# A routed layer with a quantised feed-forward block: work on GpSimd, VectorE, ScalarE and the DMA queues is divided and ordered anew

### Which function is being tuned?

```python
def xattn(h, token_ids, Wg, Wu, Wd):          # all three are ctx
    expert_ids = jnp.minimum(jnp.clip(token_ids, 0, 12499) // 3125, 3)
    for e in range(4):
        g = silu(einsum('bsd,fd->bsf', h, Wg[e]))
        u = einsum('bsd,fd->bsf', h, Wu[e])
        y = einsum('bsf,df->bsd', g * u, Wd[e])
        out = where((expert_ids == e)[..., None], y, out)

def bit_linear(x, w, b):
    scale_x = 127.0 / clip(max(abs(x), axis=-1), 1e-5)
    x_dq = clip(round(x * scale_x), -128, 127) / scale_x
    gamma_w = clip(mean(abs(w)), 1e-5)
    w_dq = clip(round(w / gamma_w), -1, 1) * gamma_w
    return x_dq @ w_dq.T + b

x = x + xattn(layernorm(x), token_ids, ctx, ctx, ctx)
h = layernorm(x)
x = x + bit_linear(silu(bit_linear(h, gate_w, gate_b)) * bit_linear(h, val_w, val_b), out_w, out_b)
```

### What was edited?

The edits are these. The three fp16 constant matrices leave the table of constants and get a DMA of their own, issued by ScalarE. The value matrix is loaded without a wait for the second gather; biases wait for the fourth gather, and the output matrix for the sixth instead of the fourth. GpSimd issues five gathers before its first reciprocal root. All four blocks of the output matrix are rounded by ScalarE (sign) and VectorE (compare). The orders of ScalarE, VectorE and TensorE in the first half are changed. TensorE's register loads stand together, with 4 filler products behind them instead of 17 among and behind them. At the end the seventh output product writes to another bank, and the second half of the last hidden tile is rounded by ScalarE instead of GpSimd.

```diff
--- before.py
+++ after.py
@@ -45,13 +45,10 @@
 UNIT = ROW + 1
 IOTA8 = UNIT + COLS
 TOK = IOTA8 + TILES
-UPPER = TOK + TILES
-ONES = UPPER + P // 2
-IOTA = ONES + P // 2
-TABLE = IOTA + P // 2
-
-
-def build(nc, x, ids, consts, eyes, ctx_t, gate_t, val_t, out_t, gate_b, val_b, out_b, out):
+TABLE = TOK + TILES
+
+
+def build(nc, x, ids, consts, pairs16, eyes, ctx_t, gate_t, val_t, out_t, gate_b, val_b, out_b, out):
     with ExitStack() as stack:
         def sb(name, shape, dt):
             return stack.enter_context(nc.sbuf_tensor(name, shape, dt))
@@ -62,11 +59,11 @@
 
         ids_sb = sb("ids_sb", [P, TILES], I32)
         consts_sb = sb("consts_sb", [P, TABLE], F32)
+        pairs_sb = sb("pairs_sb", [P, 3 * P], F16)
         eyes_sb = sb("eyes_sb", [P, 2 * P], F32)
-        upper = consts_sb[:, UPPER:ONES].bitcast(F16)
-        ones16 = consts_sb[:, ONES:IOTA].bitcast(F16)
-        iota16 = consts_sb[:, IOTA:TABLE].bitcast(F16)
-        any16 = consts_sb[:, UPPER:TABLE].bitcast(F16)
+        upper = pairs_sb[:, 0:P]
+        ones16 = pairs_sb[:, P:2 * P]
+        iota16 = pairs_sb[:, 2 * P:3 * P]
         tokens = consts_sb[:, TOK:TOK + TILES].bitcast(I32)
         ident = eyes_sb[:, 0:P]
         eye16 = eyes_sb[:, P:P + P // 2].bitcast(F16)
@@ -174,9 +171,11 @@
         qt_ps = bank[7][:, 0:256].bitcast(F16).rearrange("p (j k t) -> p j k t", j=2, k=KD)
         ct_ps = bank[7][:, 256:384].bitcast(BF16).rearrange("p (j t) -> p j t", j=2)
         o_ps = bank[6][:, 0:D]
+        next_o_ps = bank[3][:, 0:D]
 
         ids_in = sem("ids_in")
         consts_in = sem("consts_in")
+        pairs_in = sem("pairs_in")
         eyes_in = sem("eyes_in")
         x_in = [sem(f"x_in{t}") for t in range(TILES)]
         ctx_in = [sem(f"ctx_in{i}") for i in range(2)]
@@ -213,7 +212,6 @@
         gamma_made = sem("gamma_made")
         side_made = sem("side_made")
         w_q_made = sem("w_q_made")
-        w_out_made = sem("w_out_made")
         bias_scaled = sem("bias_scaled")
         bias_chain = sem("bias_chain")
         bias_parts = sem("bias_parts")
@@ -287,13 +285,13 @@
             sp.dma_start(eyes_sb[:, :], eyes).then_inc(eyes_in, 16)
             for i in range(2):
                 sp.dma_start(ctx_sb[:, 2 * i:2 * i + 2, :, :], ctx_t[:, 2 * i:2 * i + 2, :, :]).then_inc(ctx_in[i], 16)
-            sp.wait_ge(x_in[1], 16)
             load_weights(1, 0)
             load_weights(1, 1)
+            sp.wait_ge(x_in[3], 16)
             sp.dma_start(bias_sb[0:P // 2, :], gate_b).then_inc(bias_in, 16)
             sp.dma_start(bias_sb[P // 2:P, :], val_b).then_inc(bias_in, 16)
             sp.dma_start(out_b_sb[:, :], out_b.partition_broadcast(P)).then_inc(out_b_in, 16)
-            sp.wait_ge(x_in[3], 16)
+            sp.wait_ge(x_in[5], 16)
             load_weights(2, 0)
             load_weights(2, 1)
 
@@ -380,23 +378,11 @@
                 pool.wait_ge(coef_chain, c + 4)
                 pool.tensor_copy(groups[:, :, :, 5:6], spread(scale_r2, 1)).then_inc(coef_made, 1)
 
-            def quantise_out(c):
-                part = slice(c * 512, (c + 1) * 512)
-                pool.wait_ge(gamma_made, 9)
-                pool.tensor_scalar(side[:, 2, part], w_sb[:, 2, part], half[:, 2:3], None,
-                                   ALU.is_gt).then_inc(w_out_made, 1)
-                pool.tensor_scalar(w_q[:, 2, part], w_sb[:, 2, part], neg_half[:, 2:3], None,
-                                   ALU.is_lt).then_inc(w_out_made, 1)
-                pool.wait_ge(w_out_made, 3 * c + 2)
-                pool.tensor_tensor(w_q[:, 2, part], w_q[:, 2, part], side[:, 2, part],
-                                   ALU.subtract).then_inc(w_out_made, 1)
-
             pool.wait_ge(token_made, 1)
-            for t in range(4):
+            for t in range(5):
                 gather(t)
             pool.wait_ge(made, 5)
             make_rstd(0, var_eps, rstd, var_ready, rstd_made)
-            gather(4)
             gather(5)
             make_rstd(1, var_eps, rstd, var_ready, rstd_made)
             gather(6)
@@ -404,8 +390,6 @@
             make_rstd(2, var_eps, rstd, var_ready, rstd_made)
             make_rstd(3, var_eps, rstd, var_ready, rstd_made)
             split_bias()
-            quantise_out(0)
-            quantise_out(1)
             pool.wait_ge(out_b_in, 16)
             make_rstd2(0)
             make_rstd2(1)
@@ -418,13 +402,10 @@
             make_x1b(0)
             make_x1b(1)
             for j in range(TILES):
-                pool.wait_ge(scale_h_made, j + 1)
                 if j < LAST:
+                    pool.wait_ge(scale_h_made, j + 1)
                     pool.tensor_scalar(hid[:, j % 2, :], hid[:, j % 2, :], scale_h[:, j:j + 1], LIFT,
                                        ALU.mult, ALU.add).then_inc(hid_rounded, 1)
-                else:
-                    pool.tensor_scalar(hid[:, 1, 512:HIDDEN], hid[:, 1, 512:HIDDEN], scale_h[:, LAST:TILES], LIFT,
-                                       ALU.mult, ALU.add).then_inc(last_rounded[1], 1)
                 if j == 1:
                     coefficients(2)
                     coefficients(3)
@@ -437,6 +418,7 @@
 
         @block.scalar
         def _(act):
+            act.dma_start(pairs_sb[:, :], pairs16).then_inc(pairs_in, 16)
             nc.scalar.preload_act_table(ACT.Silu)
 
             def copy_ht(b):
@@ -499,39 +481,40 @@
             sum_weights(0, 1)
             find_side(0, 0)
             find_side(0, 1)
+            sum_weights(1, 0)
+            sum_weights(1, 1)
             norm1_odd(0)
             copy_ht(0)
-            sum_weights(1, 0)
-            sum_weights(1, 1)
+            find_side(1, 0)
             norm1_odd(1)
             silu(0)
             copy_ht(1)
-            find_side(1, 0)
             find_side(1, 1)
-            copy_gt(0)
             norm1_odd(2)
             silu(1)
+            copy_gt(0)
             copy_ht(2)
             norm1_odd(3)
+            sum_weights(2, 0)
             copy_gt(1)
             copy_ht(3)
-            sum_weights(2, 0)
+            sum_weights(2, 1)
             silu(2)
-            sum_weights(2, 1)
             silu(3)
-            copy_gt(2)
             silu(4)
+            find_side(2, 0)
             find_side(2, 1)
             act.wait_ge(made, 9)
+            copy_gt(2)
+            silu(5)
             norm2_odd(0)
-            silu(5)
             round_h2(0)
             round_h2(1)
             norm2_odd(1)
             copy_gt(3)
+            copy_qt(0)
             round_h2(2)
             round_h2(3)
-            copy_qt(0)
             copy_qt(1)
 
             for j in range(TILES + 1):
@@ -558,6 +541,9 @@
                 if j == 2:
                     for t in range(4, TILES):
                         round_h2(t)
+            act.wait_ge(scale_h_made, TILES)
+            act.activation(hid[:, 1, 512:HIDDEN], hid[:, 1, 512:HIDDEN], ACT.Identity, scale=scale_h[:, LAST:TILES],
+                           bias=lift[:, :]).then_inc(last_rounded[1], 1)
             act.wait_ge(last_hidt_done, 1)
             act.wait_ge(o_done, TILES - 2)
             act.activation(hid_t[:, 1, 0:KH // 2, :], last_hidt_ps[0], ACT.Identity,
@@ -587,7 +573,7 @@
 
             def quantise(i, c):
                 part = slice(c * 512, (c + 1) * 512)
-                dve.wait_ge(side_made, 2 * i + c // 2 + 1 if i < 2 else 5)
+                dve.wait_ge(side_made, 2 * i + c // 2 + 1)
                 dve.scalar_tensor_tensor(w_q[:, i, part], w_sb[:, i, part], neg_half[:, i:i + 1],
                                          side[:, i, part], ALU.is_lt, ALU.min).then_inc(w_q_made, 1)
 
@@ -616,6 +602,7 @@
             dve.tensor_tensor(in_tile[:, :, :], wide(tile_of[:, :].unsqueeze(2), [P, TILES, TILES]),
                               wide(consts_sb[:, IOTA8:IOTA8 + TILES].unsqueeze(1), [P, TILES, TILES]),
                               ALU.is_equal).then_inc(route, 1)
+            dve.wait_ge(pairs_in, 16)
             for j in range(TILES):
                 dve.tensor_scalar(in_row[:, j, :], iota16, row_of[:, j:j + 1], tokens[:, j:j + 1],
                                   ALU.is_equal, ALU.mult).then_inc(in_row_made, 1)
@@ -718,12 +705,22 @@
             def norm2_even(b):
                 norm_even(b, mean_var2, rstd2, shift2, rstd2_made, shift2_made, h2_even_made)
 
+            quantise(0, 1)
             stats1(0)
-            quantise(0, 1)
+            quantise(0, 2)
             norm1_even(0)
-            quantise(0, 2)
             stats1(1)
+            make_gamma(1)
+            norm1_even(1)
             quantise(0, 3)
+            stats1(2)
+            make_gu(0)
+            norm1_even(2)
+            quantise(1, 0)
+            stats1(3)
+            make_gu(1)
+            norm1_even(3)
+            quantise(1, 1)
             edge = [dve.value_load(edge_tile[0:1, i:i + 1], min_val=0, max_val=TILES - 1) for i in range(E - 1)]
 
             def add_y(m):
```

(66 more changed lines are left out.)

### Where does the old version spend its time?

How to read it: one execution, slowest core, us unless ns; L and a number is a source line. 1 busy time by engine, 2 the same in 40 slices (tenths; PEclk the granted TensorE clock), 3 DMA queues, 4 the chain that set the end, 5 groups by cost and what they waited for, 6 DMA issues and landing times.

```text
span 110.0 us, 1446 instructions
## 1 busy us (share of the span) xinstructions
PE 73.0 (66%) x414; PEld 44.1 (40%) x414; DVE 68.6 (62%) x202; ACT 51.2 (47%) x80; POOL 54.3 (49%) x93
## 2 busy tenths in 40 slices
PE   0253779669499999600329582959599999994530
PEld 0132114547369988400217231214256545443420
DVE  0385777124795668601643875999986799799510
ACT  4045620594869614000373316268785873675200
POOL 7007668700420008999155045334885757953750
PEclk9999999999999999997555898599999999999997
DMA  2896469971000000100000000000001010111021
GB/s 34 240 365 262 101 165 306 226 311 46 0 0 6 0 0 1 6 1 0 0 3 0 0 6 3 0 0 0 0 3 48 0 54 0 48 48 48 21 75 48
DMA packets 3455, 6.81 MB, mean 62 GB/s; under 512 B 1528, under 2 KB 1912, under 8 KB 3448
## 3 DMA queue, kind: packets, MB, share of 16 engines
q1 hardware_dynamic: 2680, 4.63, 13.4%
q0 software_dynamic: 768, 2.10, 6.6%
HBM read 5.65 MB, written 1.05 MB: 61 GB/s over the span
## 4 chain that ended last, share of the span: by engine, by line
PE 34%; DVE 24%; ACT 12%; POOL 10%; issue 9%; DMA 5%; SPq 1%; POOLq 1%; ACTq 0%; DVEq 0%
PE bank L909 7%; PE bank L855 7%; PE bank L955 6%; DVE hid L788 6%; DMA w_sb<-gate_t 5%; DVE hid_max L798 5%; ACT w_abs L466 3%; POOL w_q L388 3%; POOL side L386 3%; PE bank L980 3%; PE bank L885 2%; POOL w_q L391 2%; PE bank L959 2%; ACT side L472 2%; PE bank L865 2%
## 5 line engine op out<-in xcount | busy, mean ns | idle before, releaser
L955 PE MATMUL bank<-w_q,qt 128*128 128x512 bf16 x64 | 17.8, 403 | 5.8 <-DVE hid L788 4.7
L544 ACT ACTIVATE gate_act<-bank,deq 128x512 f32<-128x512 f32 x16 | 10.9, 691 | 11.4 <-PE bank L959 11.2
L788 DVE SCALAR_TENSOR_TENSOR hid<-bank,deq,gate_act 128x512 f32<-128x512 f32 x16 | 11.7, 746 | 4.3 <-ACT gate_act L544 4.3
L334 POOL TENSOR_TENSOR rstd<-var_eps,minus_half 128x2 f32<-128x2 f32 x8 | 6.6, 833 | 14.6 <-DVE var_eps L675 14.5
L423 POOL TENSOR_SCALAR hid<-hid,scale_h 128x1024 f32<-128x1024 f32 x7 | 8.0, 1147 | 11.1 <-DVE scale_h L803 11.1
L320 POOL DMA_INDIRECT x_sb<-x,token_at x8 | 8.0, 998 | 8.0 <-DVE token_at L626 6.1
L909 PE MATMUL bank<-ctx_sb,gt 128*128 x32 | 9.5, 450 | 3.6 <-ACT gt L460 3.6
L478 ACT ACTIVATE h<-x_sb,shift,rstd 128x256 f32<-128x256 f32 x8 | 4.6, 592 | 12.8 <-DVE shift L679 12.8
L955 PEld LDWEIGHTS bank<-w_q,qt 128*128 128x128 bf16 x64 | 5.8, 101 | 11.9 <-DVE hid L788 5.4
L798 DVE TENSOR_REDUCE hid_max<-hid 128x1 f32<-128x1024 f32 (+1 forms) x8 | 9.2, 1154 | 0.3
L327 POOL DMA_INDIRECT out<-result,token_at x8 | 8.1, 1007 | 2.7 <-DVE result L794 1.7
(11 more groups left out here) (118 smaller groups left out, 146.5 us busy)
## 6 DMA issues: line engine op xcount, KB each, us to landing
w_sb<-gate_t SPq DMA_DIRECT2D x2, 512.0 KB, 5.6
ctx_sb<-ctx_t SPq DMA_DIRECT2D x2, 512.0 KB, 7.6
w_sb<-val_t SPq DMA_DIRECT2D x2, 512.0 KB, 4.8
w_sb<-out_t SPq DMA_DIRECT2D x2, 512.0 KB, 8.9
consts_sb<-table SPq DMA_DIRECT2D x1, 130.0 KB, 2.9
eyes_sb<-eyes SPq DMA_DIRECT2D x1, 128.0 KB, 5.9
x_sb<-x,token_at POOLq DMA_INDIRECT x8, 5.5
out_b_sb<-out_b SPq DMA_DIRECT2D x1, 128.0 KB, 7.5
```

The lines of the kernel that those rows point to most:

```text
L544: act.activation(gate_act[:, j % 2, c * 512:(c + 1) * 512], gv_ps[2 * c], ACT.Silu, scale=deq[:, j, 0:1]).then_inc(gate_made, 1)
L788: dve.scalar_tensor_tensor(hid[:, j % 2, part], gv_ps[2 * c + 1], deq[:, j, 1:2], gate_act[:, j % 2, part], ALU.mult, ALU.mult).then_inc(h ...
L955: pe.matmul(gv_ps[2 * c + i], qt[:, j, k, :], gate_val[i][:, k, c * 512:(c + 1) * 512], start=(k == 0), stop=False)
```

### How fast was the old version?

| | us |
|---|---|
| median of 3 runs | 113.1 (111.08 to 114.25) |
| the profiled execution's own time | 111.83 |
| its span in the profile | 110.0 |
| TensorE matmul busy | 73.0 |
| VectorE busy | 68.6 |
| GpSimd busy | 54.3 |
| ScalarE busy | 51.2 |

### What did the forecast say?

The prediction saw a chain of waits handed from engine to engine, GpSimd's two output-weight blocks the largest place touched. Gains of 4.8 + 0.5 + 3 + 1 = 9.3 us off 113.1 gave 103.8 us, range 100.0 to 108.5.

### What happened to the run time?

Faster: a run takes 10.2% less time than it did.

The change makes the kernel faster: 100.32 us, the median of 4 runs (100.05 to 100.89), against 112.84 us for the kernel before (4 runs, 111.08 to 114.25). The ratio is 0.898, 95% interval 0.885 to 0.910. Some runs lie over 1.5% above the quickest of their kernel; the ratios and intervals in this document leave these slow runs out, while medians and ranges count all runs. The profiled executions took 111.83 us before and 100.89 us after, with spans of 110.0 and 99.1 us, so the two traces cover 10.9 of the 12.5 us between the medians. The rest is that the profiled execution of before was one of its quicker ones, and that of after the slowest of its four.

A forecast was written before the change was run, and what follows sets the result against it.

The forecast's parts named there:

- Roots: Second normalisation's reciprocal roots, behind GpSimd's two output-weight blocks: without these they move from 51.2 to about 46.4, 4.8 us gained.
- The middle orders: Around the second normalisation: silu 5 no longer stands behind it, which may give another 0.5 us.
- Gathers: Sixth gather, read at 27.14 with the third matrix in flight: expected near 20 us with that matrix behind it; 3 us taken.
- The end: Seventh output's 2.33 us wait for a bank and GpSimd's 0.97 us last rounding: a second bank and ScalarE give 1 us.
- strongest rival: Early second matrix delays first gathers about 6 us and takes the gathers' 3 us: 112.8 us, no gain; within 2% 0.06.

### Why was the prediction right, and where it was not?

**The main cause.** The kernel before let its second normalisation stand behind unrelated work: GpSimd rounded half of the output matrix (8.65 us, 42.54 to 51.19) ahead of the reciprocal roots, while the variances were ready at 44.82. With the two blocks only moved a few lines down in the kernel before, and nothing else changed, the kernel took 106.65 us instead of 112.86 (104.5 to 106.89 against 111.55 to 115.98): 6.2 of the 12.5 us. In its trace the wait of the roots fell from 6.37 to 0.15 us, and in the trace of after it is 0.14 us.

**The forecast** was 9.3 us gained from 113.1, or 103.8 us, with a range of 100.0 to 108.5; measured were 12.5 us and 100.3, just inside the lower end. Direction and main cause were right, the size was too small, and one of the four terms rested on a wrong reading. Term by term:

- *Roots, forecast 4.8 us, measured 6.2.* The prediction took GpSimd's two blocks for the cause, which is right, but charged VectorE 1.5 us for two more quantisations ahead of the variances. They take 1.4 us there and delay the variances by only 0.2. From the second addition of expert results (39.91 before, 37.48 after) to the variances took 4.91 us before and 5.13 after. With the blocks given back to GpSimd in the kernel after, and so without these two quantisations on VectorE, the same stretch took 4.91 us again, as VectorE then waited 0.97 us for TensorE in it. Before, the scaling of the biases (0.5 us) and the third threshold (0.6 us) stood there; the change moved them ahead of it, where VectorE waits anyway (1.51 us idle just before the threshold).

- *The middle orders, forecast 0.5 us, the term sized worst: 2.9 us by the traces.* The prediction saw only that ScalarE's last activation of expert results (silu 5) no longer stands behind the second normalisation. It missed that VectorE now finds the first scales ahead of the last expert's gating, and that the transposes of the first rounded tiles, and ScalarE's copies of them, now come ahead of the last expert product instead of behind it. With these orders alone put back in the kernel after, it took 104.13 us, 3.8 more than 100.32. Its trace has the last expert product 0.9 us later, TensorE idle 1.14 us behind that product until a copy is done, and the first hidden tile 4.4 us later in all. How this divides among the three orders was not run.

- *Gathers, forecast 3 us, wrong as a cause.* The prediction read that the sixth gather, issued at 17.13, was read only at 27.14, and took the ten microseconds for its delay. But the same row said that VectorE had waited only 0.53 us for it: until 26.21 VectorE was busy with, or waiting for, product 0 and the second threshold, which stood ahead of the third pair in its own list. With only the transfers put in the new order the kernel before took 112.94 us beside 112.55, no change. The variances do come 2.2 us earlier in the kernel after. It reads the third pair's statistics at 19.72, ahead of its wait for product 0, which its new order allows. But with the third matrix alone put back ahead of the sixth gather, VectorE waited 1.28 us for the gather and normalised the third pair's tile at the same time, 24.34 against 24.33, so no run shows a gain from the earlier gather. How the 2.2 us divide among the early orders, the smaller table of constants (the first comparison starts at 3.50 us instead of 4.12) and the loads was not run. That 3 us forecast lie near 2.2 measured is luck: the cause named for them is not the one at work.

- *The end, forecast 1 us, measured 1.0 by the traces.* The seventh output product no longer waits 2.33 us for the sixth result to leave the bank; it starts 0.15 us behind its own input's copy, for which TensorE still stands idle 1.30 us. The last rounding takes ScalarE 0.81 us where it took GpSimd 0.97. Neither was run by itself.

- *Not forecast: 1.4 us given back in the loop.* From the first hidden tile to the rounding of the seventh took 30.49 us before and 31.87 after. The stretches show why, the first five of after (the first of them, ahead of the loop, holds the last expert product) and the last two of before. Columns: stretch, length, busy time and count of PE, PEld, DVE, ACT and POOL, granted clock (1.00 is 2.4 GHz, 0.50 is 1.2 GHz), DMA share, GB/s.

```profile
49.00:51.40 2.40, 2.37 (x6) 1.65 (x6) 1.51 (x3) 0.72 (x2) 1.70 (x5) 0.50 0.01 3
...
58.40:68.50 10.10, 8.44 (x31) 2.92 (x30) 8.78 (x22) 4.74 (x8) 5.44 (x16) 0.50 0.00 1
62.00:69.00 7.00, 6.96 (x28) 3.02 (x30) 5.75 (x13) 3.17 (x6) 4.03 (x16) 0.54 0.00 1
69.00:75.00 6.00, 5.95 (x51) 3.25 (x51) 4.39 (x9) 4.89 (x9) 3.39 (x4) 1.00 0.06 22
55.99:87.86 31.87, 28.93 (x178) 13.78 (x182) 27.26 (x57) 19.15 (x30) 18.32 (x31) 0.84 0.05 17
...
68.00:71.20 3.20, 3.12 (x8) 0.82 (x9) 3.10 (x9) 0.65 (x1) 0.78 (x1) 0.50 0.00 0
67.28:97.77 30.49, 26.95 (x181) 13.00 (x182) 27.23 (x57) 19.16 (x30) 18.18 (x32) 0.94 0.05 18
```

In the kernel after TensorE has half its clock for 10.1 us of the loop, from 58.4 to 68.5; in the kernel before for 3.2 us, from 68.0 to 71.2. From 62 to 69 us TensorE is busy 6.96 of 7.00 us, nearly all of it at half clock, so it sets the pace there: four matmuls of gate and value take 1.89 us where they take 1.04 at full clock. Over the whole loop the granted clock was 0.84, and 0.94 before. In the kernel after with the old middle orders, where the loop began later, the loop took 30.49 us again, also at 0.94. Ahead of the fall at 58.4 TensorE had stood idle 2.42 us, until 56.80, but before too it stood idle 2.42 us ahead of its fall, until 68.08; why the clock stayed low three times as long was not run. The Trainium skill, "TensorE: Matmul & The Clock Gate", section "What's actually happening", says that TensorE's clock is halved unless recent activity releases it; the traces agree so far as each fall comes at the end of such an idle stretch or behind it.

The prediction named as its strongest rival that the value matrix, issued early, would hold back the first gathers by about 6 us. It held them back by far less: the first pair was read at 13.81 us, behind a wait of 1.44 us for its gather, against 12.75 for its first tile before, and the kernel before with the new transfers alone took no longer.

That GpSimd was the wrong place for this rounding also shows in its rows: three operations of 1.57, 1.56 and 1.15 us for one block, 4.3 us, where VectorE takes 0.75 and ScalarE 0.57 (half of 1.14). The Trainium skill, "GPSIMD Engine Reference", section 3.1 "Elementwise — side-by-side cycle accounting", measures a two-input addition on GpSimd at 1.96 times VectorE's time; the trace has 1.57 us for a comparison with one tensor input against 0.75 for VectorE's two-input operation, 2.1 times, though these are not the same operation. Yet moving the work off GpSimd was not needed for the 6.2 us: its place in the list was what cost them.

### What carries over to other kernels?

When an engine off the main path makes a small result that everything waits for (here a root of 0.7 us), look at what stands ahead of it in its program order, and move the long work behind it first; whether the work then also moves to another engine is a second question. What such a move gains, as long as what comes behind has slack, is the part of the long work still left when the small result's inputs are ready: the same 8.65 us cost 6.4 us in one surrounding and 2.55 us in another. Before a late transfer is blamed, read the idle time in front of its reader, not the time between issue and reading: a reader that waited 0.53 us gains at most 0.53 us from an earlier transfer unless its own list is reordered too.

### What did the runs show of the hardware that was not expected?

- Register loads on TensorE cost about the same with and without work between them. Eleven loads with four fillers behind them left TensorE idle 6.86 us, until 15.70; eleven loads with a filler of 0.50 us behind each took from 9.95 to 17.00 before. That is 0.62 and 0.64 us for each load, so putting them together saved nothing there.

- The first expert product took 1.99 us in one trace of the kernel before and in the one with the transfers alone, but 3.78 us in the one with the blocks moved, which has the same 17 fillers, and 3.75 us or more in all five traces of the kernel after and its variants. In one of these, with the third matrix issued earlier, the second product took 3.77 us as well. The fillers among the loads do not decide it: with 15 fillers the kernel after still needed 3.75 us. What does was not settled. The granted clock of these stretches is shown as 1.00 all the same:

```profile
19.20:23.00 3.80, 3.79 (x10) 2.97 (x11) 1.84 (x6) 1.28 (x2) 2.29 (x3) 1.00 0.65 182
```

  The product's 3.78 us match those that the last expert product takes at a granted clock of 0.50 (3.75 us before), so durations are the safer reading. The Trainium skill, "TensorE: Matmul & The Clock Gate", section "Seeing it yourself", warns that the clock events in traces can be unreliable; this row would agree if the clock is what slowed the product, which no run shows. The one run of 104.5 us with the blocks moved lies about 2 us under the others of that kernel, near the 1.8 us that a quick product is worth; it was not traced, so that this is its reason is a guess.
